# Two attention stages whose first loads and constants are done in the stage that precedes each, and first biases stored together

## The edit

In stage a the sync queue now also issues, between its stores, the loads of b's first keys, of the queries of three units and of the first values, from iteration 22 on (BT + 6, of 36); GpSimd sets their constant rows. The tiles that hold them outlive the stage. In m the sync queue first stores the pads and the table ES, and from period 29 (of 43) loads f's first keys, two units of queries and the first values; the table's arithmetic moves there too, and its sources are fetched in b with the other weights. In f the four bias tiles of unit 0 are stored one behind the other and then loaded; before, store and load alternated. What the changed stages b and f still set up is the buffers that the first units do not use.

```diff
-def qkv_stage(nc, sem, pre, rope, ident, X, src, QKS, VS, kept=None):
+def qkv_stage(nc, sem, pre, rope, ident, X, src, QKS, VS, first, kept=None):
...
+                if n == FIRST_LOADS:
+                    sp.wait_ge(rows_set, 5)
+                    for i in range(2):
+                        sp.wait_ge(qk_stored[i], 64 * (BT // 8))
+                        sp.wait_ge(v_stored[i], 16 * (BT // 4))
+                    load_key_stack(sp, first["KS"][0], QKS, 0, 0, sem("b_k_loaded0"))
+                if n in (FIRST_LOADS + 3, FIRST_LOADS + 6, FIRST_LOADS + 9):
+                    I = (n - FIRST_LOADS) // 3 - 1
+                    load_query_stack(sp, first["QS"][I], QKS, 0, 0, I, sem(f"b_q_loaded{I}"))
+                if n == FIRST_LOADS + 11:
+                    sp.dma_start(first["V"][0][:, :, :], VS[0, 0, :, :, :]).then_inc(sem("b_v_loaded0"), 16)
                 if n < T and n % 2:
                     b, j = n // BT, n % BT - 1
...
+            key_stack = first["KS"][0]
+            pool.wait_ge(vst_set, 2)
+            for i in range(3):
+                pool.memset(first["QS"][i][0:32, 2:4, :], 0.0).then_inc(rows_set, 1)
+            pool.wait_ge(rows_set, 3)
+            pool.memset(key_stack[0:32, 2:4, :], 1.0).then_inc(rows_set, 1)
+            pool.wait_ge(rows_set, 4)
+            pool.memset(key_stack[SROWS:SROWS + 2, 0:2, :], 1.0).then_inc(rows_set, 1)
+            pool.wait_ge(rows_set, 5)
...
+def load_key_stack(eng, KS, QKS, quad, b, loaded):
+
+    for high in range(2):
+        feats = slice((quad * QUAD + 2 * high) * D, (quad * QUAD + 2 * high + 2) * D)
+        for g in range(len(SPLIT_K)):
+            eng.dma_start(KS[stack_slice(g, high), 2 * high:2 * high + 2, :],
+                          QKS[b, 1, SPLIT_K[g], feats, :].rearrange("(h d) t -> d h t", d=D)).then_inc(loaded, 16)
+
+
+def load_query_stack(eng, QS, QKS, quad, b, I, loaded):
+
+    for high in range(2):
+        feats = slice((quad * QUAD + 2 * high) * D, (quad * QUAD + 2 * high + 2) * D)
+        for g in range(len(SPLIT_Q)):
+            part = QKS[b, 0, SPLIT_Q[g], feats, I * BLK:(I + 1) * BLK]
+            eng.dma_start(QS[stack_slice(g, high), 2 * high:2 * high + 2, :], part.rearrange("(h d) t -> d h t", d=D)).then_inc(loaded, 16)
...
-        KS = [sb(f"KS{i}", [P, QUAD, N], BF16) for i in range(2)]
-        QS = [sb(f"QS{i}", [P, QUAD, BLK], BF16) for i in range(4)]
-        V = [sb(f"V{i}", [P, BT, QUAD * DP]) for i in range(2)]
+        KS = first["KS"] + [sb("KS1", [P, QUAD, N], BF16)]
+        QS = first["QS"] + [sb("QS3", [P, QUAD, BLK], BF16)]
+        V = first["V"] + [sb("V1", [P, BT, QUAD * DP])]
...
-            for u in range(3):
-                load_queries(u)
-            load_values(0)
-            sp.wait_ge(set_up, 8)
+            sp.wait_ge(set_up, 3)
...
-            for i in range(2):
-                pool.memset(KS[i][0:32, 2:4, :], 1.0).then_inc(set_up, 1)
-                pool.memset(KS[i][SROWS:SROWS + 2, 0:2, :], 1.0).then_inc(set_up, 1)
-            for i in range(4):
-                pool.memset(QS[i][0:32, 2:4, :], 0.0).then_inc(set_up, 1)
+            pool.memset(QS[3][0:32, 2:4, :], 0.0).then_inc(set_up, 1)
+            pool.memset(KS[1][0:32, 2:4, :], 1.0).then_inc(set_up, 1)
+            pool.memset(KS[1][SROWS:SROWS + 2, 0:2, :], 1.0).then_inc(set_up, 1)
...
-            key_loads(act, 0)
...
-            for t, d in ((EK, "ek_rev"), (EV, "ev_rev")):
-                sp.dma_start(t[:, :, :], src[d].rearrange("(k p) e -> p k e", p=P)).then_inc(setup_loaded, 16)
-            for t, d in ((EKL, "ek"), (EVL, "ev")):
-                sp.dma_start(t[:, :], src[d][MAXPOS - 1].partition_broadcast(P)).then_inc(setup_loaded, 16)
-            load_queries(0)
-            load_queries(1)
-            load_keys(0)
-            sp.wait_ge(set_up, 2)
-            for s in range(RS_SLOTS):
-                sp.dma_start(RS[s, :, :, P + MAXPOS:RPITCH], PAD[:, :, 0:P]).then_inc(pads, 16)
-                sp.dma_start(RS[s, :, :, 0:P], PAD[:, :, P:2 * P]).then_inc(pads, 16)
-            for s in range(2):
-                sp.dma_start(PS[s, :, :, 0:P], PAD[:, :, P:2 * P]).then_inc(pads, 16)
-            sp.dma_start(PS[0, :, :, P:2 * P], PAD[:, :, P:2 * P]).then_inc(pads, 16)
-            sp.wait_ge(set_up, 10)
-            for g in range(len(SPLIT_K)):
-                sp.dma_start(ES[stack_rows(g), :], ET[SPLIT_K[g]]).then_inc(stacked, 16)
-            load_values(0)
-            sp.wait_ge(pads, 16 * (2 * RS_SLOTS + 3))
-            for p in range(-2, NU):
+            for t in range(4):
+                store_bias(0, t)
+            for t in range(4):
+                load_bias(0, t)
+            for p in range(-1, NU):
                 if p >= 0:
                     for t in range(4):
                         load_rel(p, t)
-                if -1 <= p < NU - 3:
+                if p < NU - 3:
                     load_queries(p + 3)
                 if p >= 0 and p % 4 == 1 and p // 4 + 1 < NU // 4:
                     load_keys(p // 4 + 1)
                     load_values(p // 4 + 1)
-                probs, bias = -1 <= p < NU - 1, p < NU - 2
+                probs, bias = p < NU - 1, p < NU - 2
                 if probs:
...
+            sp.wait_ge(pad_set, 2)
+            for k in range(RS_SLOTS):
+                sp.dma_start(RS[k, :, :, P + MAXPOS:RPITCH], PAD[:, 0, :, :]).then_inc(pads, 16)
+                sp.dma_start(RS[k, :, :, 0:P], PAD[:, 1, :, :]).then_inc(pads, 16)
+            for k in range(2):
+                sp.dma_start(PS[k, :, :, 0:P], PAD[:, 1, :, :]).then_inc(pads, 16)
+            sp.dma_start(PS[0, :, :, P:2 * P], PAD[:, 1, :, :]).then_inc(pads, 16)
+            sp.wait_ge(table_parts, 4)
+            for g in range(len(SPLIT_K)):
+                sp.dma_start(first["ES"][stack_rows(g), :], ET[SPLIT_K[g]][:, :]).then_inc(stacked, 16)
             for p in range(PERIODS + 1):
+                if p == FIRST_LOADS:
+                    for i in range(2):
+                        sp.wait_ge(qk_stored[i], 64 * (BT // 8))
+                        sp.wait_ge(v_stored[i], 16 * (BT // 4))
+                    load_relative_keys(sp, first["KS"][0], QKS, 0, 0, sem("f_k_loaded0"))
+                if p in (FIRST_LOADS + 2, FIRST_LOADS + 4):
+                    I = (p - FIRST_LOADS) // 2 - 1
+                    load_relative_queries(sp, first["QS"][I], QKS, 0, 0, I, sem(f"f_q_loaded{I}"))
+                if p == FIRST_LOADS + 6:
+                    sp.dma_start(first["V"][0][:, :, :], VS[0, 0, :, :, :]).then_inc(sem("f_v_loaded0"), 16)
...
+            pool.wait_ge(vst_set, 2)
+            nc.gpsimd.memset(first["EVR"][:, :, :], 0.0).then_inc(rows_set, 1)
+            pool.wait_ge(rows_set, 1)
+            for i, value in enumerate((BIG, 0.0)):
+                nc.gpsimd.memset(PAD[:, i, :, :], value).then_inc(pad_set, 1)
...
+            pool.wait_ge(shifted["d"], T)
+            nc.gpsimd.memset(first["KS"][0][SROWS:SROWS + 2, :, :], 1.0).then_inc(ones_set, 1)
+            pool.wait_ge(ones_set, 1)
...
+                    pe.wait_ge(tables_made, 1)
+                    for k in range(2):
+                        ins = nc.tensor.transpose(pB[0:D, k * P:(k + 1) * P], ED[:, k, :], ident[:, :])
+                    ins.then_inc(table_turned, 1)
...
+            nc.vector.tensor_tensor(ED[:, :, :], wt["ER"][:, :, :], wt["EK"][:, :].unsqueeze(1).broadcast_to([P, 2, D]), ALU.subtract).then_inc(tables_made, 1)
+            dve.wait_ge(rows_set, 1)
+            nc.vector.tensor_tensor(first["EVR"][:, :, 0:D], wt["VR"][:, :, :], wt["EV"][:, :].unsqueeze(1).broadcast_to([P, 2, D]), ALU.subtract).then_inc(tables_made, 1)
...
+            def split_table():
+                dve.wait_ge(table_turned, 1)
+                nc.vector.tensor_copy(ET[0][:, :], pB[0:D, 0:MAXPOS]).then_inc(table_parts, 1)
+                dve.wait_ge(table_parts, 1)
+                nc.vector.tensor_tensor(EREST[:, :], pB[0:D, 0:MAXPOS], ET[0][:, :], ALU.subtract).then_inc(table_parts, 1)
+                dve.wait_ge(table_parts, 2)
+                nc.vector.tensor_copy(ET[1][:, :], EREST[:, :]).then_inc(table_parts, 1)
+                dve.wait_ge(table_parts, 3)
+                nc.vector.tensor_tensor(ET[2][:, :], EREST[:, :], ET[1][:, :], ALU.subtract).then_inc(table_parts, 1)
+
             for p in range(PERIODS):
+                if p == 2:
+                    split_table()
...
+                                       ("ER", [P, 2, D], halves(a["L1_ek_rev"])), ("VR", [P, 2, D], halves(a["L1_ev_rev"]))):
```

More of the change, by code:

```diff
@@ L86, in qkv_stage @@
     mid_ready, lo_ready, products = sem(pre + "mid_ready"), sem(pre + "lo_ready"), sem(pre + "products")
-    minus_made, vst_set = sem(pre + "minus_made"), sem(pre + "vst_set")
+    minus_made, vst_set, rows_set = sem(pre + "minus_made"), sem(pre + "vst_set"), sem(pre + "rows_set")
```

(88 more changed lines are left out.)

## The computation

```
x = L0_attn_x
x = _layernorm(x + _L0_attn_ref(x, ...))     # q, k rotated; softmax(q k' / 4) v; projection
x = _layernorm(x + _L0_ffn_ref(x, ...))      # sigmoid routers, products along the tree, leaves
x = _layernorm(x + _L1_attn_ref(x, ...))     # the attention below
x = _layernorm(x + _L1_ffn_ref(x, ...))

# _L1_attn_ref
rel = jnp.tril(idx[:, None] - idx[None, :])
rk = embk[rel]
rv = embv[rel]
att = jnp.einsum('bhtd,bhsd->bhts', q, k) * scale + jnp.einsum('bhtd,tsd->bhts', q, rk)
att = jnp.where(causal[None, None], att, -jnp.inf)
att = jax.nn.softmax(att, axis=-1)
y = jnp.einsum('bhts,bhsd->bhtd', att, v) + jnp.einsum('bhts,tsd->bhtd', att, rv)
```

## Where the time went without the edit

| what | value |
|---|---|
| median of 3 runs | 3327.45 us |
| profiled execution | 3327.33 us, span 3325.5 us |
| PE busy | 3024.1 us (91%) |
| DVE busy | 2537.2 us (76%) |
| ACT busy | 2316.0 us (70%) |
| POOL busy | 336.5 us (10%) |
| DMA, share of 16 engines (main queue) | 43.0% |

### One profiled run, no edit

The page is one execution under the profiler, slowest core; times in us unless marked ns, Lnnn a source line. Parts: engine busy times, 40 slices in busy tenths (PEclk is TensorE's granted clock), DMA queues, the critical chain, the costliest instruction groups (busy, mean ns, idle before and its releaser), DMA issues. The chain is left out here.

```text
span 3325.5 us, 73205 instructions
## 1 busy us (share of the span) xinstructions
PE 3024.1 (91%) x28756; PEld 1362.8 (41%) x28756; DVE 2537.2 (76%) x4696; ACT 2316.0 (70%) x4177; POOL 336.5 (10%) x1109
## 2 busy tenths in 40 slices
PE   9669999999999999997997499999999999999888
PEld 6412333333333333333775144444444444545443
DVE  7688999999999999991775485958686777768345
ACT  3237888888888888886453277677777777776755
POOL 0220000000000000001664100010000000100000
PEclk9879999999999999999999599999999999999999
DMA  5520101010101010000134898988898989888311
GB/s 192 169 82 11 43 11 43 11 43 11 43 11 43 11 43 11 11 2 1 58 108 148 263 305 280 304 284 279 277 301 283 304 272 303 285 291 297 103 67 39
DMA packets 340375, 469.23 MB, mean 141 GB/s; under 512 B 28256, under 2 KB 314944, under 8 KB 337472
## 3 DMA queue, kind: packets, MB, share of 16 engines
q1 hardware_dynamic: 337408, 462.70, 43.0%
q10 hardware_dynamic: 576, 1.57, 0.2%
q0 software_dynamic: 2048, 0.27, 0.1%
HBM read 249.18 MB, written 214.70 MB: 139 GB/s over the span
## 5 line engine op out<-in xcount | busy, mean ns | idle before, releaser
L573 DVE TENSOR_REDUCE b_MX<-b_pS 128x2 f32<-128x1024 f32 x1024 | 1204.9, 1221 | 132.4 <-PE b_pS L462 121.5
L556 ACT ACTIVATE b_PT<-b_pST 128x512 f32<-128x512 f32 x2048 | 1064.6, 601 | 221.6 <-PE b_pST L491 221.5
L491 PE MATMUL b_pST<-b_QS,b_KS 98*32 98x512 bf16 (+1 forms) x8192 | 629.3, 383 | 8.0 <-ACT b_PT L556 7.1
L1027 DVE TENSOR_REDUCE f_MX<-f_pS 128x1 f32<-128x512 f32 (+3 forms) x896 | 468.1, 583 | 87.2 <-PE f_pS L877 44.3
L504 PE MATMUL b_pO<-b_PT,b_V 128*32 128x512 f32 x4096 | 531.7, 595 | 0.2 <-ACT b_PT L556 0.2
L990 ACT ACTIVATE f_PT<-f_pST 128x768 f32<-128x768 f32 (+3 forms) x480 | 339.2, 717 | 250.6 <-PE f_pST L935 247.5
L491 PEld LDWEIGHTS b_pST<-b_QS,b_KS 98*32 98x32 bf16 (+1 forms) x8192 | 218.0, 95 | 535.3 <-ACT b_PT L556 390.1
L462 PE MATMUL b_pS<-b_KS,b_QS 64*128 64x512 bf16 x2048 | 367.1, 394 | 62.5 <-DVE b_MX L573 30.7
L993 ACT ACTIVATE f_PT<-f_pST 128x1024 f32<-128x1024 f32 (+2 forms) x448 | 370.7, 865 | 60.5 <-PE f_pST L877 60.2
L1033 DVE CUSTOM_DVE_ANT_0 f_BD<-f_pS,f_BD 128x384 f32<-128x384 f32 (+2 forms) x512 | 254.7, 529 | 151.9 <-PE f_pS L875 69.3
L875 PE MATMUL f_pS<-f_KS,f_QS 96*128 96x512 bf16 (+3 forms) x1004 | 288.1, 338 | 47.6 <-DVE f_MX L1033 25.1
(11 more groups left out here) (189 smaller groups left out, 2919.0 us busy)
## 6 DMA issues: line engine op xcount, KB each, us to landing
f_BD<-RS SPq DMA_DIRECT2D x128, 768.0 KB, 5.5
PS<-f_BD SPq DMA_DIRECT2D x112, 768.0 KB, 7.1
RS<-f_RB SPq DMA_DIRECT2D x128, 512.0 KB, 6.7
f_REL<-PS SPq DMA_DIRECT2D x128, 512.0 KB, 8.7
QKS<-a_PARTS SPq DMA_DIRECT2D x32, 384.0 KB, 4.4
b_QS<-QKS SPq DMA_DIRECT2D x384, 32.0 KB, 2.1
QKS<-m_PARTS SPq DMA_DIRECT2D x32, 384.0 KB, 4.4
f_QS<-QKS SPq DMA_DIRECT2D x192, 64.0 KB, 5.5
```

Of the source, the lines that this page charges most:

```text
L491: ins = nc.tensor.matmul(bank[k:k + DP, :], KS[u // UNITS % 2][rows, h, j * P + k:j * P + k + DP], QS[u % 4][rows, h, :], start=True, stop ...
L556: nc.scalar.activation(PT[s % PTS][:, h, :], pST[n % ST_BANKS][:, :], ACT.Exp).then_inc(st_taken, 1)
L573: nc.vector.tensor_reduce(part, pS[n % S_TILES][:, :, :], AX_X, ALU.max).then_inc(item_taken, 1)
L1027: nc.vector.tensor_reduce(MX[g % 2][:, h, 3 - cc:4 - cc], bank[:, 0:width], AX_X, ALU.max).then_inc(item_taken, 1)
```

## Measured

The edit saved 1.2% of the run time.

The changed kernel takes 3285.95 us (median of 4 runs, 3280.04 to 3294.78) against 3325.14 us before (4 runs, 3318.23 to 3332.39); the ratio is 0.9881, 95% interval 0.9857 to 0.9904. It is 39 us faster.

A forecast was written before the change was run, and what follows sets the result against it. The prediction took the kernel as a row of stages with barriers, TensorE idle at each attention's head. 7 (b) + 28.6 (f) + 5 (biases) - 2 (m) is about 39 us off 3327.45, giving 3289 us, range 3278 to 3304.

The forecast's parts named there:

- The way to the other side: Stages a and m: added loads and pads stall VectorE, costing over 40 us, time about 3335 us; chance of slower 0.02.

## Looking back

### Why the prediction was right, and which terms were mis-sized

**The main cause.** The kernel became 39 us faster because stage f, the causal attention, no longer begins with its own setup. With the pads, the table of relative keys, and the first keys, queries and values put back at the head of f, and nothing else changed, the kernel took 3313.57 us against 3285.95, and in the trace the first maxima of f, turned for the exponents, were ready 29.6 us later after the stage's start. The prediction had this term as 28.6 us, read as the distance from the stage's start (1820.03 us) to the first score matmul (1848.70 us). It came off one for one, since between the barrier and that matmul every engine did nothing but this setup or waited for it.

**The biases.** The prediction expected 5 us from storing the four first bias tiles together and then loading them, a chain of round trips shortened. With the stores and loads in turn again the fourth maximum came 29.9 us after f's first matmul instead of 24.1: 5.8 us. The estimate of 22 us for this distance, which the prediction did not work out, was 2 us too short. Of the some 7 us that it would give only 5 were counted, because of the busy queue behind it; that came out about right, but for another reason: the distance itself shrank by less. By times alone (3295.33 us, ratio 0.9906, 0.9878 to 0.9934) this term is not separated from the changed kernel, though the median is 9.4 us higher. The traces show the 5.8 us up to the fourth maximum; that they last to the end is likely and not shown, since the rest of f varies by more between traces.

**The head of b: the step that failed.** The prediction had 11.8 us gained at the head of stage b, the full attention, by having its first loads issued in stage a (the queries, keys and values of the first layer), and 5 us lost at the end of stage a, net 7. The net was 0.4 us. The direction of the argument held, that the sync queue of stage a has no room, but the loss was 11.1 us: the stage's barrier moved from 146.9 to 158.0 us. Of these, 7.7 us are issuing (the last store is issued until 150.8 us instead of 143.1).

The prediction's own sum for this was miscounted twice: from the store at 95.04 us, four groups of 7.9 us and five periods of stores at 4.7 us end at 150.1 us, 7 us late and not 5; and fewer stores than five periods' worth stood there, six of values and sixteen of queries and keys, some 18 us at the rates of the kernel before, with which its sum ends at 144.6 us, only 1.5 us late. That its 5 us come near the 7.7 is luck. What was missing is some 6 us of issuing: the four groups of twelve loads took 34.4 us and not 31.6 (8.9 and 10.0 us for the two issued right behind four stores, 7.7 and 7.8 for the others), the value load took 1.1 us to issue, and the rest is one wait of 1.1 us and slightly slower stores.

The other 3.4 us of the delay had not been counted at all: the 1 MB load of the values was issued between the last stores, while the DMA engines were busy throughout, and the barrier waits for the landing of those stores. With that load alone moved to b, the barrier followed the last issue by 3.8 us instead of 7.2. With all of b's loads back in b the kernel took 3286.71 us, the same. With only the keys and the first unit's queries loaded in stage a (24 loads of 32 or 128 KB instead of 48, and no values) the barrier came at 147.1 us, b's first matmul at 147.3, and the kernel took 3276.06 us: in the traces the gain of 11 us was there to be had, and the loads that nobody waited for had eaten it (the times alone do not separate this kernel from the changed one).

**The stage between.** The prediction charged 2 us for the table's arithmetic, the pads and the extra fetches. Stage m (between the two attentions) was 3.1 us shorter instead, and this is not the change's doing: with all that had moved into it taken out again it took 269.7 us, while the same code of m took 268.3 to 273.2 us in five kernels that differ elsewhere. So nothing shows that the charge was needed, and 3.1 us of the 37.5 between the two profiled spans are no effect of the change.

**The sum.** Forecast: 7 + 28.6 + 5 - 2, about 39 us. Found in the traces: 0.4 at b's head, -0.5 in the rest of b, 3.1 in m, 34.2 at f's head (with the setup back in f 29.6 of them return, and the grouping of the biases is worth 4.6 to 5.8), 0.3 in the rest: 37.5 us. The time of 3289 us was forecast and 3285.95 us measured, but the closeness is partly luck, two errors of opposite sign: 6.6 us too much at b's head, and 5.7 us too little for f's head (0.6) and m (5.1), of which 3.1 us are no effect of the change.

**The way to the other side.** Added loads stalling VectorE in stage a did not happen: its last operation there ended at 140.3 us before and at 140.4 us after. Though the last store of values was issued 7.8 us late, no tile waited for its buffer long enough to show.

### What to carry to other kernels

Work moved ahead of a barrier is free only if the queue that takes it has gaps before the stage's last stores: add up issuing time from the point of insertion to the last store, at the rate measured beside that stage's own traffic, and put no large load in front of a store for which the barrier waits. Move only what the next stage needs at once; here 24 small loads gave 11 us and all 48 with the values 0.4. A setup chain that passes through several engines and the DMA queue (constants, table, store, matmul) was the best candidate here: its whole length came off, because the stage before had room for it.

### What the runs showed that had not been expected

Code that is the same took different times in the traces, by more than some effects looked for. Stage m, unchanged among these kernels, took 269.9 us in the changed kernel, 273.2 with stage b's first loads issued in b again, 271.5 with only the keys and the first unit's queries loaded in a, 268.3 with the biases stored and loaded in turn and 269.9 with only the values moved to b. From f's first turned maxima (f_MT) to the end it was 1445.3, 1440.2, 1436.9, 1446.2 and 1444.0 us. These are single executions, so it is not shown that the kernel makes the difference: the four executions of the changed kernel alone lie between 3280.04 and 3294.78 us, and they fall in the order of their mean granted clock of TensorE (0.971, 0.970, 0.968, 0.967 from the shortest to the longest). The traces compared with each other were not equally placed in this spread either: the changed kernel's was its third shortest of four, and that of the kernel with only keys and the first unit's queries in a was its shortest. Part of the difference in m is seen in TensorE's clock. Here are the ten microseconds from 1570 on in the view by stretches (span, busy us of PE, PEld, DVE, ACT and POOL, granted clock, DMA share, GB/s), first of the changed kernel:

```profile
1570.00:1580.00 10.00, 6.46 (x30) 4.93 (x31) 7.50 (x34) 4.01 (x10) 6.15 (x21) 1.00 0.00 0
```

and of the one with b's loads back in b, whose m has the same code and began 0.75 us later:

```profile
1570.00:1580.00 10.00, 7.20 (x26) 5.20 (x26) 6.18 (x27) 3.32 (x10) 4.93 (x16) 0.83 0.00 0
```

The granted clock was 1.00 in one and 0.83 in the other (1.00 is the level of 2.4 GHz, 0.5 that of 1.2 GHz), and the stage was 3.3 us longer in the second. The kernel before, whose m began at 1547.0 us, 0.1 us before the changed kernel's, and took 273.0 us, shows the lower clock too:

```profile
1570.00:1580.00 10.00, 7.17 (x26) 5.18 (x26) 6.16 (x27) 3.39 (x9) 4.96 (x17) 0.83 0.00 0
```

So the 3.1 us by which m was shorter after the change go with the clock, and with all that had moved into m taken out again this row shows 1.00 as well. Why the clock was lower in some executions, and what made the difference after the first f_MT, stays open. A difference of 5 us between two kernels of this length is therefore read at the place that was changed, and not from the span.
